# An MoE layer's end stage: mixing two experts' rows by transposes after a scaled sum, or by products with diagonal gate matrices

## The chip, the cores and the metric

The kernel runs on one core of a Trainium2 chip. A core has five engines with queues of their own: TensorE (PE in the profile; PEld is its weight loads), VectorE (DVE), ScalarE (ACT), GpSimd (POOL) and SyncE (SP), which here issues DMAs. The metric is the device time of one execution in microseconds (us).

## What is computed

A small language-model tower on 2048 tokens (8 x 256): embedding lookup, a linear attention layer, and a mixture-of-experts layer, each added to its input. The change is in the mixture. Sixteen experts (4 groups of 4) each have a hidden layer of 768; a token goes to the best expert of each of its two best groups, with a gate weight for each. In the reference:

```python
pg = softmax(x @ Wg + bg);      gw, gi = top_k(pg, 2)
pe = softmax(x @ We[g] + be);   ew, ei = top_k(pe, 1)
h  = gelu(x @ W1[g,e] + b1);    oe = h @ W2[g,e] + b2
grp = sum(oe[ei] * ew);         out = sum(grp[gi] * gw)
y = out @ Wp + bp
return (y - mean(y)) * rsqrt(var(y) + 1e-5) * gamma + beta
```

So the last part needs, for each token, the sum of two experts' rows by two weights, times a 192 x 192 matrix, and a layer norm.

## The kernel before, in words

Until about 75 us the kernel computes the embedding, the attention and the gates, and sorts the 4096 pairs of token and expert into tiles of 128 rows that share one expert. Then comes the expert loop, a step per tile. In step t GpSimd gathers the token rows of step t + 6 (`gather`, L499) and scatters the results of step t to their place in memory (`scatter`, L505); TensorE turns the rows (L1208), multiplies by W1 (L1221) and by W2 (L1234); ScalarE applies the gelu (L651); VectorE copies (L945, L972, L974). SyncE loads the experts' weights. The first 32 steps (FULL = 8 rounds of SLOTS = 4) always run. The loop over rounds 8 to 11, steps 32 to 47, asks in each step whether the tile exists (`used`); a dead step does nothing. In steps 4 to 19 GpSimd also adds `bet` to a tile of the residual `h2` (L532).

When the last scatter has landed, SyncE raises `moe_done`, and the end stage runs on 16 tiles of 128 tokens:

- SyncE (L434) loads for each of 8 pairs of tiles both experts' rows into `ys[:, k, i, :]` (k the expert, i the tile), one DMA for both k. It later stores each finished pair of tiles (L439).
- TensorE first issues nine filler products (`keep_busy`, L1195).
- ScalarE scales the first expert's row by its weight (`scaled`, L670). VectorE multiplies the second by its weight and adds (`mix`, L1004), into `mixw`, which beside the 192 sums holds 16 columns of weights per expert (for the experts' output bias) and a one.
- TensorE turns the mixed tile by two transposes (L1274, L1275), ScalarE copies them out of the accumulator banks (`turned_mix`, L540), and TensorE multiplies by the centred output matrix (`two`, L1042 and L1043; the turn of tile i + 1 goes ahead of the product of tile i).
- ScalarE squares the result with a running sum (`square`, L680).
- For groups of 4, 4, 4, 2 and 2 tiles (`GROUPS`) VectorE and ScalarE compute the inverse root of the variance (L1022, L686, L1030 to L1033); then VectorE scales each tile (`scaled_down`, L1010) and adds `h2` to each pair of tiles (L1015).

Each engine works off its own written order; semaphores hold the engines together. VectorE's order before: in turn i the mix of tile i, and one scaling of an older tile (two, after the last mix).

## Time and profile before

| what | before |
|---|---|
| median of 3 runs | 289.12 us |
| lowest and highest run | 287.26 and 291.41 us |
| the profiled execution | 289.36 us |
| its span, first to last instruction | 287.5 us |
| TensorE, VectorE, ScalarE, GpSimd busy | 243.6, 131.6, 117.3, 124.8 us |

The profile shows one execution. Its time is 1.86 us longer than its span; the rest lies around the span. An instruction on TensorE is shown in two parts, a weight load (LDWEIGHTS) and a product (MATMUL), and a float32 product that isn't a transpose as two of each: these are called records here. The end of a TensorE record is modelled, so records that overlap in the pipeline are best read by their starts. The granted clock is that of TensorE, 1.00 for 2.4 GHz and 0.50 for 1.2 GHz. "x3" counts the instructions that a row merges; in brackets stands the idle time before them and what ended it.

### The profile page before, as it was taken

The page shows a single profiled execution, that of the slowest core. Times are in us where ns is not written, and L with a number is a line of the kernel's source. Part 1 is how long each engine was busy: PE and PEld are TensorE (multiplying, and loading weights), DVE is VectorE, ACT ScalarE, POOL GpSimd, SP SyncE. Part 2 cuts the span into 40 slices and gives each one's busy share as a digit, 9 for nine tenths or more (in the row PEclk, how much of TensorE's full clock was granted, in tenths as well). Part 3 has the DMA queues.
Part 4 walks back from the last instruction along what each step waited for, and adds up shares of the span by engine and source line. Part 5 has one row for each costly group of instructions (what it writes and reads, how often), then busy time and mean ns, then how long its engine had stood idle before and what let it go on. Part 6 is the DMA issues. An engine that isn't in the chain of part 4 may idle for free.

```text
span 287.5 us, 8710 instructions
## 1 busy us (share of the span) xinstructions
PE 243.6 (85%) x3013; PEld 225.9 (79%) x3013; DVE 131.6 (46%) x491; ACT 117.3 (41%) x436; POOL 124.8 (43%) x152
## 2 busy tenths in 40 slices
PE   7899995305789799999999999999999999758960
PEld 7677763003679799999999999999999999756740
DVE  7627888898262243223313322331332232304795
ACT  3435556506024242442443344244334334408960
POOL 5775550750533254575566556445544541210000
PEclk9979999555569999999999999999999999979996
DMA  4410442234999994888538238695299120039022
GB/s 79 81 29 11 111 112 56 67 99 98 226 237 216 220 248 154 183 221 212 167 98 204 68 99 202 150 239 154 73 245 233 60 71 27 27 117 337 29 84 108
DMA packets 55034, 39.20 MB, mean 136 GB/s; under 512 B 30130, under 2 KB 52164, under 8 KB 55012
## 3 DMA queue, kind: packets, MB, share of 16 engines
q1 hardware_dynamic: 50004, 26.51, 39.6%
q0 software_dynamic: 5008, 12.43, 15.1%
q8 instruction: 10, 0.16, 0.2%
q14 instruction: 12, 0.10, 0.1%
HBM read 30.36 MB, written 8.55 MB: 135 GB/s over the span
## 4 chain that ended last, share of the span: by engine, by line
PE 55%; issue 15%; DVE 11%; POOL 7%; ACT 7%; DMA 4%; POOLq 0%; SPq 0%; DVEq 0%; ACTq 0%
PE pA L1221 21%; PE pY L1234 18%; POOL y_rows L505 3%; POOL xg L499 3%; PE pY L1141 2%; PE pA L1157 2%; PE pX L1208 2%; DVE ys L1010 2%; PE pY L1142 2%; ACT ys L642 2%; DVE ys L1015 2%; DMA ys<-y_rows 2%; DMA xg<-x_rows,token_of 1%; PE pY L1165 1%; PE pY L1085 1%
## 5 line engine op out<-in xcount | busy, mean ns | idle before, releaser
L651 ACT ACTIVATE hT<-pA,b_s 128x128 f32<-128x128 f32 x234 | 64.6, 375 | 112.5 <-PE pA L1221 112.5
L1221 PE MATMUL pA<-xs,W_s 64*128 64x128 f32 x1404 | 90.1, 279 | 3.0 <-issue 2.2
L1221 PEld LDWEIGHTS pA<-xs,W_s 64*128 64x128 f32 x1404 | 84.7, 192 | 3.5 <-issue 3.5
L1234 PE MATMUL pY<-W_s,hT 64*128 64x192 f32 x936 | 83.8, 323 | 1.0 <-DVE yo L974 1.0
L1234 PEld LDWEIGHTS pY<-W_s,hT 64*128 64x128 f32 x936 | 76.5, 187 | 1.1 <-issue 1.1
L505 POOL DMA_INDIRECT y_rows<-yo,dest_of x39 | 38.6, 990 | 76.7 <-DVE yo L974 76.7
L972 DVE COPY yo<-pY 128x192 f32<-128x192 f32 x39 | 13.9, 358 | 110.0 <-PE pY L1234 110.0
L499 POOL DMA_INDIRECT xg<-x_rows,token_of x41 | 39.9, 974 | 22.8 <-issue 8.9
L945 DVE COPY xs<-pX 128x192 f32<-128x192 f32 x82 | 25.3, 350 | 9.3 <-PE pX L1208 6.3
L462 POOL TENSOR_SCALAR x<-h,mu,rs 128x192 f32<-128x192 f32 x16 | 16.5, 1038 | 17.7 <-DVEq L842 9.5
L1208 PEld LDWEIGHTS pX<-ident,xg 64*128 64x128 f32 x246 | 16.3, 142 | 2.9 <-issue 2.9
L449 POOL DMA_INDIRECT emb<-n_L_tok_embed_table_dram,ids x16 | 15.3, 958 | 6.6 <-issue 4.6
L1208 PE MATMUL pX<-ident,xg 64*128 64x64 f32 x246 | 15.9, 226 | 2.3 <-DMA xg<-x_rows,token_of 1.4
L974 DVE TENSOR_TENSOR yo<-pY,yo 128x192 f32<-128x192 f32 x39 | 13.9, 357 | 1.4
L1004 DVE SCALAR_TENSOR_TENSOR mixw<-ys,wk 128x192 f32<-128x192 f32 x16 | 6.6, 418 | 12.2 <-ACT ys L670 12.0
L1195 PE MATMUL pA<-ident 128*128 128x128 f32 x36 | 8.1, 420 | 3.9 <-SPq L433 3.9
L1195 PEld LDWEIGHTS pA<-ident 128*128 128x128 f32 x36 | 7.6, 322 | 4.2 <-SPq L433 4.2
L670 ACT ACTIVATE ys<-ys,wk 128x192 f32<-128x192 f32 x16 | 7.1, 450 | 9.0 <-DMA ys<-y_rows 9.0
L532 POOL TENSOR_TENSOR h<-h,bet 128x192 f32<-128x192 f32 x16 | 9.7, 603 | 0.4
L1141 PE MATMUL pY<-PT,lowT 128*128 128x212 f32 x32 | 9.2, 368 | 0.4 <-ACT bb L540 0.4
L1142 PE MATMUL pY<-bb,lT 128*128 128x212 f32 x32 | 8.3, 342 | 0.0
L549 ACT ACT_TABLE_LOAD x6 | 7.7, 1283 | 1.1 <-issue 1.1
(241 smaller groups left out, 263.4 us busy)
## 6 DMA issues: line engine op xcount, KB each, us to landing
W_s<-in_L_ffn_W_dram SPq DMA_DIRECT2D x30, 288.0 KB, 4.2
W_s<-in_L_ffn_W_dram SPq DMA_DIRECT2D x15, 576.0 KB, 7.3
x_rows<-x SPq DMA_DIRECT2D x16, 192.0 KB, 2.7
ys<-y_rows SPq DMA_DIRECT2D x8, 384.0 KB, 6.0
out_dram<-ys SPq DMA_DIRECT2D x8, 192.0 KB, 1.9
xg<-x_rows,token_of POOLq DMA_INDIRECT x41
y_rows<-yo,dest_of POOLq DMA_INDIRECT x39
emb<-n_L_tok_embed_table_dram,ids POOLq DMA_INDIRECT x16, 2.5
```

Of the source, the lines that this page charges most:

```text
L449: pool.indirect_dma_start(emb[:, i, :], None, table, bass.IndirectOffsetOnAxis(ap=ids[:, i:i + 1].bitcast(U32), axis=0)).then_inc(gathered ...
L462: ins = pool.tensor_scalar(x2[:, i, 0:D], h2[:, i, :], mu2[:, i:i + 1], rs2[:, i:i + 1], ALU.subtract, ALU.mult)
L499: pool.indirect_dma_start(xg[u][:, :], None, x_rows, bass.IndirectOffsetOnAxis(ap=token_of[:, t:t + 1].bitcast(U32), axis=0)).then_inc(tok ...
L505: pool.indirect_dma_start(y_rows, bass.IndirectOffsetOnAxis(ap=dest_of[:, t:t + 1].bitcast(U32), axis=0), yo[u][:, :], None).then_inc(sent ...
L651: ins = nc.scalar.activation(hT[v][:, j * P:(j + 1) * P], units(v, j), ACT.Gelu, bias=b1_s[u][:, j:j + 1])
L945: ins = V.tensor_copy(xs[v][:, :, n * DR:(n + 1) * DR], pX[n][:, 0:D].rearrange("p (g t) -> p g t", g=DG))
L1141: pe.matmul(ps_o[:, c, :], lowT[:, b, :], PT[:, c, :], start=True, stop=False)
L1142: mm = pe.matmul(ps_o[:, c, :], lT[:, q, c * P:(c + 1) * P], bb[:, q, :], start=False, stop=True)
L1195: pe.matmul(scratch, ident[:, :], ident[:, :], start=True, stop=True)
L1208: mm = pe.transpose(pX[n][:, g * DR:(g + 1) * DR], xg[u][rows, g * P:(g + 1) * P], ident[rows, rows])
L1221: mm = pe.matmul(units(v, n * HB + j), W1_s[u][rows, g, j * P:(j + 1) * P], xs[v][rows, g, :], start=(g == 0 and j == 0), stop=(g == DG - ...
L1234: mm = pe.matmul(pY[n][:, 0:D], hT[v][rows, j * P:(j + 1) * P], W2_s[u][rows, j, :], start=(j == 0), stop=(j == HC - 1))
```

## The change

The scaling and the mix go. In their place TensorE multiplies each expert's rows, as the loaded weights, by a diagonal matrix of the gate weights: this turns the rows, scales them, and adds the two experts in the accumulator bank at once. GpSimd builds the 32 diagonal matrices (2 experts x 16 tiles, 128 x 128 each) in steps 4 to 31 of the expert loop. The experts' one-hot choices are copied behind the rows in `ys` (columns 192 to 207) before the loop, so the same products make the bias columns; the row of ones is preset. The results go to `x2`, not into `ys`. The loads are split by expert, 16 DMAs instead of 8. Dead steps of TensorE's loop issue two filler products, and 12 instead of 9 stand after the loop. ScalarE takes the roots straight from the sums (scale and bias in the instruction), at the turn where the squares of the group are done; VectorE's order of the end stage is written anew, by groups.

```diff
@@ -199,8 +199,8 @@
         inv = sb("inv", [P, 4, ST])
         token_of = sb("token_of", [P, STP], I32)
         dest_of = sb("dest_of", [P, ST], I32)
-        mixw = sb("mixw", [P, NT, D + EX + 1])
-        wsel = sb("wsel", [P, NT, EX])
+        diag = sb("diag", [P, K, NT, P])
+        root_eps = sb("root_eps", [P, 1])
 
         xg = [sb(f"xg{u}", [P, ROW]) for u in range(SLOTS)]
         xs = [sb(f"xs{u}", [P, DG, P]) for u in range(2)]
@@ -210,7 +210,7 @@
         hT = [sb(f"hT{u}", [P, H]) for u in range(2)]
         yo = [sb(f"yo{u}", [P, D]) for u in range(SLOTS)]
 
-        ys = sb("ys", [P, K, NT, D])
+        ys = sb("ys", [P, K, NT, D + EX])
         room = ys[:, 0, :, :].rearrange("p i d -> p (i d)").bitcast(F16)
         hot_lane = room[:, 0:K * NT * P].rearrange("p (m l) -> p m l", l=P)
         hot_tile = room[:, K * NT * P:K * NT * (P + ST)].rearrange("p (m t) -> p m t", t=ST)
@@ -220,7 +220,7 @@
         mixT_r = sb("mixT_r", [DR + EX + 1, 2, P])
         idle = sb("idle", [P, 8])
         warm = sb("warm", [P, P])
-        fin = ys[:, 0, :, :]
+        fin = x2[:, :, :]
 
 
         pA = [ctx.enter_context(nc.psum_tensor(f"pA{u}", [P, 1024], F32)) for u in range(2)]
@@ -263,7 +263,7 @@
             return banks[i // 2 % 6][:, i % 2 * D:(i % 2 + 1) * D]
 
         GROUPS = [(0, 4), (4, 8), (8, 12), (12, 14), (14, 16)]
-        ROOT_AT = {hi + 4: (g, lo, hi) for g, (lo, hi) in enumerate(GROUPS)}
+        ROOT_AT = {hi + 2: (g, lo, hi) for g, (lo, hi) in enumerate(GROUPS)}
 
         ids_in = sem("ids_in")
         gathered = [sem(f"gathered{b}") for b in range(B)]
@@ -296,6 +296,7 @@
         resid = sem("resid")
         tok_in = [sem(f"tok_in{u}") for u in range(SLOTS)]
         w1_in = [sem(f"w1_in{u}") for u in range(SLOTS)]
+        wk_known, diag_done, choice_in = sem("wk_known"), sem("diag_done"), sem("choice_in")
         w2_in = [sem(f"w2_in{u}") for u in range(SLOTS)]
         sent = [sem(f"sent{u}") for u in range(SLOTS)]
         xs_mm, xs_ev, up_mm, gelu_done, down_mm, y_ev = (sem(n) for n in (
@@ -303,8 +304,8 @@
         w1_free, w2_free = sem("w1_free"), sem("w2_free")
         moe_done, y_half, pe_passed = sem("moe_done"), sem("y_half"), sem("pe_passed")
         ys_in = [sem(f"ys_in{b}") for b in range(B)]
-        y1w, mix_done, mixT_mm, mixT_ev, proj_mm, fin_done, fin_out = (sem(n) for n in (
-            "y1w", "mix_done", "mixT_mm", "mixT_ev", "proj_mm", "fin_done", "fin_out"))
+        mixT_mm, mixT_ev, proj_mm, fin_done, fin_out = (sem(n) for n in (
+            "mixT_mm", "mixT_ev", "proj_mm", "fin_done", "fin_out"))
         var3, sd3, squared, z_done, centred = (sem(n) for n in ("var3", "sd3", "squared", "z_done", "centred"))
 
         W1_e = W1.rearrange("g e d h -> (g e) d h")
@@ -432,8 +433,8 @@
                 sp.wait_ge(sent[u], (used + (SLOTS - 1 - u)) // SLOTS * 16)
             sp.sem_inc(moe_done, 1)
             for b in range(B):
-                sp.dma_start(ys[:, :, CB * b:CB * b + CB, :].rearrange("p k i d -> p k (i d)"),
-                             y_load[:, :, CB * b:CB * b + CB, :].rearrange("k p i d -> p k (i d)")).then_inc(ys_in[b], 16)
+                for k in range(K):
+                    sp.dma_start(ys[:, k, CB * b:CB * b + CB, 0:D], y_load[k, :, CB * b:CB * b + CB, :]).then_inc(ys_in[b], 16)
             for b in range(B):
                 sp.wait_ge(fin_done, b + 1)
                 sp.dma_start(out_b[b], fin[:, CB * b:CB * b + CB, :]).then_inc(fin_out, 16)
@@ -528,6 +529,14 @@
                 else:
                     with pool.If(used > t):
                         scatter(t)
+                if SLOTS <= t < FULL * SLOTS:
+                    if t == SLOTS:
+                        pool.wait_ge(wk_known, 1)
+                    span = (FULL - 1) * SLOTS
+                    for n in range(K * NT * (t - SLOTS) // span, K * NT * (t - SLOTS + 1) // span):
+                        k, i = n // NT, n % NT
+                        pool.tensor_scalar(diag[:, k, i, :], ident[:, :], wk[:, k, i:i + 1], 1.0, ALU.mult,
+                                           ALU.mult).then_inc(diag_done, 1)
                 if SLOTS <= t < SLOTS + NT:
                     pool.tensor_tensor(h2[:, t - SLOTS, :], h2[:, t - SLOTS, :], bet[:, :], ALU.add).then_inc(resid, 1)
             for u in range(SLOTS):
@@ -665,31 +674,26 @@
 
             load_table(ACT.Sqrt)
 
-            def scaled(i):
-                act.wait_ge(ys_in[i // CB], 16)
-                nc.scalar.activation(ys[:, 0, i, :], ys[:, 0, i, :], ACT.Copy, scale=wk[:, 0, i:i + 1]).then_inc(y1w, 1)
-
             def turned_mix(j):
                 act.wait_ge(mixT_mm, j + 1)
                 at_least(act, proj_mm, j - 1)
                 copy(mixT_m[:, j % 2, :], pX[j % 2][:, 0:P])
-                copy(mixT_r[:, j % 2, :], pX[j % 2][0:DR + EX + 1, P:2 * P], mixT_ev)
+                copy(mixT_r[0:DR + EX, j % 2, :], pX[j % 2][0:DR + EX, P:2 * P], mixT_ev)
 
             def square(i):
                 act.wait_ge(proj_mm, i // 2 * 2 + 2)
-                nc.scalar.activation(ys[:, 1, i, :], ps_y(i), ACT.Square, accum_out=ss3[:, i:i + 1]).then_inc(squared, 1)
-
-            for i in range(NT + 5):
+                nc.scalar.activation(ys[:, 1, i, 0:D], ps_y(i), ACT.Square, accum_out=ss3[:, i:i + 1]).then_inc(squared, 1)
+
+            for i in range(NT + 3):
+                if i < NT:
+                    turned_mix(i)
                 if i in ROOT_AT:
                     g, lo, hi = ROOT_AT[i]
-                    act.wait_ge(var3, g + 1)
-                    nc.scalar.activation(sd3_s[:, lo:hi], ve3[:, lo:hi], ACT.Sqrt).then_inc(sd3, 1)
-                if i < NT:
-                    scaled(i)
+                    act.wait_ge(squared, hi)
+                    nc.scalar.activation(sd3_s[:, lo:hi], ss3[:, lo:hi], ACT.Sqrt, bias=root_eps[:, 0:1],
+                                         scale=0.25 / D).then_inc(sd3, 1)
                 if 2 <= i < NT + 2:
-                    turned_mix(i - 2)
-                if 4 <= i < NT + 4:
-                    square(i - 4)
+                    square(i - 2)
 
         @block.vector
         def _(dve):
@@ -708,8 +712,9 @@
             nc.vector.memset(ones[:, :], 1.0)
             nc.vector.memset(carry[:, :, :], 1.0)
             nc.vector.memset(unit[:, :], 1.0)
+            nc.vector.memset(root_eps[:, :], 0.25 * EPS)
+            nc.vector.memset(mixT_r[DR:DR + EX + 1, :, :], 1.0)
             nc.vector.memset(idle[:, :], 1.0).then_inc(idle_set, 1)
-            nc.vector.memset(mixw[:, :, D + EX:D + EX + 1], 1.0)
             nc.vector.memset(mean_w[:, :], 1.0 / D)
             link(nc.vector.memset(lh[:, :, :, RANK:R1], 1.0))
             nc.vector.memset(carry[:, :, 0:1], 0.0)
@@ -955,14 +960,12 @@
                 link(V.tensor_tensor(wg_[:, :, :], group, pmax[:, :, 1:C], ALU.mult))
                 link(V.tensor_reduce(wk[:, k, :], wg_[:, :, :], AX.X, ALU.add))
                 link(V.tensor_tensor(wk[:, k, :], wk[:, k, :], gw, ALU.mult))
+            dve.sem_inc(wk_known, 1)
 
             turned(1, 1)
 
             for k in range(K):
-                V.tensor_tensor(placed[:, k, :, :], sel[:, k, :, :],
-                                wk[:, k, :].unsqueeze(2).to_broadcast([P, NT, EX]), ALU.mult)
-            link(V.tensor_copy(wsel[:, :, :], sel[:, 0, :, :]))
-            link(V.tensor_tensor(mixw[:, :, D:D + EX], placed[:, 0, :, :], placed[:, 1, :, :], ALU.add))
+                V.tensor_copy(ys[:, k, :, D:D + EX], sel[:, k, :, :]).then_inc(choice_in, 1)
 
             def body(t, u, i):
                 v = u % 2
@@ -999,11 +1002,6 @@
 
             dve.wait_ge(resid, NT)
 
-            def mix(i):
-                dve.wait_ge(y1w, i + 1)
-                V.scalar_tensor_tensor(out=mixw[:, i, 0:D], in0=ys[:, 1, i, :], scalar=wk[:, 1, i:i + 1],
-                                       in1=ys[:, 0, i, :], op0=ALU.mult, op1=ALU.add).then_inc(mix_done, 1)
-
             def scaled_down(i):
 
                 dve.wait_ge(proj_mm, i + 1)
@@ -1014,25 +1012,28 @@
                     dve.wait_ge(z_done, i + 1)
                     V.tensor_tensor(fin[:, tiles, :], fin[:, tiles, :], h2[:, tiles, :], ALU.add).then_inc(fin_done, 1)
 
-            pending = []
-            for i in range(NT + 5):
-                if i in ROOT_AT:
-                    g, lo, hi = ROOT_AT[i]
-                    dve.wait_ge(squared, hi)
-                    V.tensor_scalar(ve3[:, lo:hi], ss3[:, lo:hi], 0.25 / D, 0.25 * EPS, ALU.mult, ALU.add).then_inc(var3, 1)
-                if i < NT:
-                    mix(i)
-                for j in pending[0:2 if i >= NT else 1]:
+            def roots_of(g, lo, hi, older):
+
+                tiles = slice(lo, hi)
+                dve.wait_ge(squared, hi)
+                link(V.tensor_scalar(ve3[:, tiles], ss3[:, tiles], 0.25 / D, 0.25 * EPS, ALU.mult, ALU.add))
+                for j in older[0:2]:
                     scaled_down(j)
-                pending = pending[2 if i >= NT else 1:]
-                if i in ROOT_AT:
-                    dve.wait_ge(sd3, g + 1)
-                    link(V.reciprocal(rs3[:, lo:hi], sd3_s[:, lo:hi]))
-                    link(V.tensor_tensor(tn3[:, lo:hi], rs3[:, lo:hi], ve3[:, lo:hi], ALU.mult))
-                    link(V.tensor_tensor(tn3[:, lo:hi], tn3[:, lo:hi], sd3_s[:, lo:hi], ALU.add))
-                    link(V.reciprocal(rs3[:, lo:hi], tn3[:, lo:hi]))
-                    pending = pending + list(range(lo, hi))
-            for j in pending:
+                dve.wait_ge(sd3, g + 1)
+                link(V.reciprocal(rs3[:, tiles], sd3_s[:, tiles]))
+                for j in older[2:3]:
+                    scaled_down(j)
+                link(V.tensor_tensor(tn3[:, tiles], rs3[:, tiles], ve3[:, tiles], ALU.mult))
+                for j in older[3:4]:
+                    scaled_down(j)
+                link(V.tensor_tensor(tn3[:, tiles], tn3[:, tiles], sd3_s[:, tiles], ALU.add))
+                link(V.reciprocal(rs3[:, tiles], tn3[:, tiles]))
+
+            older = range(0)
+            for g, (lo, hi) in enumerate(GROUPS):
+                roots_of(g, lo, hi, older)
+                older = range(lo, hi)
+            for j in older:
                 scaled_down(j)
 
         @block.tensor
@@ -1189,9 +1190,9 @@
                 mm = pe.matmul(ps_inv, hot_lane[:, m, :], hot_tile[:, m, :], start=(m == 0), stop=(m == K * NT - 1))
             mm.then_inc(inv_mm, 1)
 
-            def keep_busy(scratch):
-
-                for _ in range(BUSY):
+            def keep_busy(scratch, count=BUSY):
+
+                for _ in range(count):
                     pe.matmul(scratch, ident[:, :], ident[:, :], start=True, stop=True)
 
 
@@ -1263,16 +1264,25 @@
                         with pe.If(used > i * SLOTS + u + 1):
                             next_up(i * SLOTS + u, u, i)
                         down(i * SLOTS + u, u, LOAD2 * (i + 1))
+                    with pe.Else():
+                        keep_busy(pA[1][:, 0:P], 2)
 
 
             pe.wait_ge(moe_done, 1)
-            keep_busy(pA[1][:, 0:P])
+            keep_busy(pA[1][:, 0:P], 12)
             for i in range(NT + 1):
                 if i < NT:
-                    pe.wait_ge(mix_done, i + 1)
+                    if i == 0:
+                        pe.wait_ge(choice_in, K)
+                        pe.wait_ge(diag_done, K * NT)
+                    pe.wait_ge(ys_in[i // CB], 16 * K)
                     at_least(pe, mixT_ev, i - 1)
-                    pe.transpose(pX[i % 2][:, 0:P], mixw[:, i, 0:P], ident[:, :])
-                    pe.transpose(pX[i % 2][0:DR + EX + 1, P:2 * P], mixw[:, i, P:D + EX + 1], ident[:, :]).then_inc(mixT_mm, 1)
+                    for k in range(K):
+                        pe.matmul(pX[i % 2][:, 0:P], ys[:, k, i, 0:P], diag[:, k, i, :], start=(k == 0), stop=(k == K - 1))
+                    for k in range(K):
+                        mm = pe.matmul(pX[i % 2][0:DR + EX, P:2 * P], ys[:, k, i, P:D + EX], diag[:, k, i, :],
+                                       start=(k == 0), stop=(k == K - 1))
+                    mm.then_inc(mixT_mm, 1)
                 if i >= 1:
                     j = i - 1
                     if j == 0:
```

TensorE, around the end of the expert loop and the first two tiles, before (`pX` and `pY` are accumulator banks; L1195 the fillers):

```order
L1259 COMPARE_AND_BRANCH
L1195 MATMUL pA<-ident 128x128 x9
L1274 MATMUL pX<-ident,mixw 128x128
L1275 MATMUL pX<-ident,mixw 81x128
L1274 MATMUL pX<-ident,mixw 128x128
L1275 MATMUL pX<-ident,mixw 81x128
L1042 MATMUL pY<-Wp_m,mixT_m 128x192
L1043 MATMUL pY<-Wp_r,mixT_r 128x192
```

TensorE at the same place now (L1196 are the fillers, first those of a dead step, then those after the loop):

```order
L1262 UNCONDITIONAL_BRANCH
L1196 MATMUL pA<-ident 128x128 x2
L1267 UNCONDITIONAL_BRANCH
L1260 REGISTER_ALU
L1260 COMPARE_AND_BRANCH
L1196 MATMUL pA<-ident 128x128 x12
L1281 MATMUL pX<-diag,ys 128x128 x2
L1283 MATMUL pX<-diag,ys 80x128 x2
L1281 MATMUL pX<-diag,ys 128x128 x2
L1283 MATMUL pX<-diag,ys 80x128 x2
L1043 MATMUL pY<-Wp_m,mixT_m 128x192
L1044 MATMUL pY<-Wp_r,mixT_r 128x192
```

Two transposes a tile have become four products; the projection of a tile still follows the turn of the next.

VectorE, from the start of the group of tiles 12 and 13 to the start of the last group, before (`ve`, `rs`, `tn` are the steps of the root):

```order
L1022 TENSOR_SCALAR ve<-ss 128x2
L1010 SCALAR_TENSOR_TENSOR ys<-pA,rs,gam 128x192 x2
L1015 TENSOR_TENSOR ys<-ys,h 128x384
L1030 RECIPROCAL rs<-sd_s 128x2
L1031 TENSOR_TENSOR tn<-rs,ve 128x2
L1032 TENSOR_TENSOR tn<-tn,sd_s 128x2
L1033 RECIPROCAL rs<-tn 128x2
L1010 SCALAR_TENSOR_TENSOR ys<-pY,rs,gam 128x192 x2
L1015 TENSOR_TENSOR ys<-ys,h 128x384
L1022 TENSOR_SCALAR ve<-ss 128x2
```

VectorE at the same place now:

```order
L1019 TENSOR_SCALAR ve<-ss 128x2
L1008 SCALAR_TENSOR_TENSOR x<-pA,rs,gam 128x192 x2
L1013 TENSOR_TENSOR x<-x,h 128x384
L1023 RECIPROCAL rs<-sd_s 128x2
L1008 SCALAR_TENSOR_TENSOR x<-pA,rs,gam 128x192
L1026 TENSOR_TENSOR tn<-rs,ve 128x2
L1008 SCALAR_TENSOR_TENSOR x<-pA,rs,gam 128x192
L1013 TENSOR_TENSOR x<-x,h 128x384
L1029 TENSOR_TENSOR tn<-tn,sd_s 128x2
L1030 RECIPROCAL rs<-tn 128x2
L1019 TENSOR_SCALAR ve<-ss 128x2
```

The group's root now has all four tiles of the group before between its steps, and a group's own tiles are scaled only after the next group's squares.

## Rows read from the trace of the kernel before

**Rows 1.** Busy time by stretch: PE, PEld, DVE, ACT, POOL, clock, DMA share, GB/s

```profile
251.00:255.00 4.00, 0.06 (x3) 0.01 (x1) 0.72 (x2) 0.00 (x0) 0.97 (x1) 1.00 0.08 27
255.00:260.00 5.00, 4.07 (x20) 3.83 (x20) 0.65 (x2) 0.96 (x3) 0.00 (x0) 0.66 0.77 241
260.00:272.00 12.00, 10.93 (x65) 9.10 (x64) 6.96 (x23) 10.81 (x52) 0.00 (x0) 1.00 0.50 180
272.00:287.50 15.50, 5.78 (x32) 4.61 (x32) 12.16 (x43) 5.86 (x32) 0.00 (x0) 0.84 0.25 90
```

**Rows 2.** Timeline, start of the end stage: start, duration, engine, line, operation

```profile
254.99 3.91 PE L1195 MATMUL pA<-ident 128*128 128x128 f32 x18 [3.94 <-SPq L433]
255.00 3.99 SPq L435 DMA_DIRECT2D ys<-y_rows  x8
258.78 0.80 ACT L670 ACTIVATE ys<-ys,wk 128x192 f32<-128x192 f32 x2 [8.70 <-DMA ys<-y_rows]
...
259.82 0.33 PE L1274 MATMUL pX<-ident,mixw 128*128 128x128 f32 x1 [0.93 <-DVE mixw L1004]
```

**Rows 3.** Busy time of one microsecond among the fillers

```profile
256.00:257.00 1.00, 1.00 (x6) 1.00 (x6) 0.00 (x0) 0.00 (x0) 0.00 (x0) 0.50 0.85 117
```

**Rows 4.** Timeline of PE, one tile without a gap, and the 16th turn

```profile
262.48 0.27 PE L1274 MATMUL pX<-ident,mixw 128*128 128x128 f32 x1
262.60 0.27 PE L1275 MATMUL pX<-ident,mixw 128*81 128x128 f32 x1
262.70 0.49 PE L1042 MATMUL pY<-Wp_m,mixT_m 128*128 128x192 f32 x2
263.03 0.49 PE L1043 MATMUL pY<-Wp_r,mixT_r 81*128 81x192 f32 x2
...
276.08 0.33 PE L1274 MATMUL pX<-ident,mixw 128*128 128x128 f32 x1
```

**Rows 5.** Timeline of DVE, tail of the end stage

```profile
278.06 0.74 DVE L1010 SCALAR_TENSOR_TENSOR ys<-pA,rs,gam 128x192 f32<-128x192 f32 x2
278.84 0.56 DVE L1015 TENSOR_TENSOR ys<-ys,h 128x384 f32<-128x384 f32 x1
279.32 0.16 DVE L1022 TENSOR_SCALAR ve<-ss 128x2 f32<-128x2 f32 x1
...
283.69 0.17 DVE L1033 RECIPROCAL rs<-tn 128x2 f32<-128x2 f32 x1
283.89 0.74 DVE L1010 SCALAR_TENSOR_TENSOR ys<-pY,rs,gam 128x192 f32<-128x192 f32 x2
284.67 0.56 DVE L1015 TENSOR_TENSOR ys<-ys,h 128x384 f32<-128x384 f32 x1
```

**Rows 6.** Timeline of PE, fillers of the program's first microseconds

```profile
6.17 0.72 PE L1049 MATMUL pX<-ident 128*128 128x128 f32 x5
```

**Rows 7.** Timeline of ACT, one tile of the end stage

```profile
263.35 0.26 ACT L540 ACTIVATE mixT_m<-pX 128x128 f32<-128x128 f32 x1
...
263.87 0.21 ACT L680 ACTIVATION_READ_ACCUMULATOR ys<-pY 128x1 f32 x1
```

**Rows 8.** Groups of POOL: busy us, mean ns of one, idle before

```profile
L505 POOL DMA_INDIRECT y_rows<-yo,dest_of x39 | 38.6, 990 | 76.7 <-DVE yo L974 76.7
L462 POOL TENSOR_SCALAR x<-h,mu,rs 128x192 f32<-128x192 f32 x16 | 16.5, 1038 | 17.7 <-DVEq L842 9.5 <-DVEq L854 8.2
L532 POOL TENSOR_TENSOR h<-h,bet 128x192 f32<-128x192 f32 x16 | 9.7, 603 | 0.4
```

**Rows 9.** Timeline of POOL, steps with and without the addition

```profile
135.02 1.00 POOL L505 DMA_INDIRECT y_rows<-yo,dest_of  x1 [1.44 <-DVE yo L974]
...
139.22 1.00 POOL L505 DMA_INDIRECT y_rows<-yo,dest_of  x1 [1.43 <-DVE yo L974]
...
240.46 0.98 POOL L505 DMA_INDIRECT y_rows<-yo,dest_of  x1 [3.21 <-DVE yo L974]
244.65 0.97 POOL L505 DMA_INDIRECT y_rows<-yo,dest_of  x1 [3.21 <-DVE yo L974]
```

## The prediction

> **What bounds the kernel now.** I read the busy time by stretch first, then the timeline of the end stage, engine by engine, and last the groups of GpSimd's loop work. The change touches almost only the end stage, so the reader should first see how that stage is built. From 251 to 255 TensorE is busy 0.06 us of 4 [rows 1]: its last expert product ends at 251.06, and until 255 the last rows are still being written out. Then nine filler products run, 18 records in 3.91 us, or 0.217 us each [rows 2], while the granted clock is 0.50, that is 1.2 GHz [rows 3]. They end as the first rows land: ScalarE's first scaling starts at 258.78, and TensorE's first turn at 259.82, after VectorE's first mix [rows 2].
>
> From there to the end three engines share the work. Between 260 and 272, ScalarE is busy 10.81 us of 12 and TensorE 10.93, at full clock [rows 1]. TensorE's share, though, is mostly overlap of pipelined records: where it runs without a gap, the four parts of a tile start at 262.48, 262.60, 262.70 and 263.03. So two turns take 0.22 us, half a projection 0.33 and the whole 0.65, together 0.87 [rows 4]. The 16 tiles need 13.9 us of that, but the 16th turn starts at 276.08 [rows 4], 16.26 after the first, or 1.08 us a tile. ScalarE sets this pace: beside the copies and squares it makes a scaling for each tile, two of them in 0.80 us [rows 2]. After 272 VectorE is the busy one, 12.16 us of 15.5 [rows 1], and finishes the tiles it could not finish earlier; its last addition ends at 284.67 + 0.56 = 285.23 [rows 5], and the span ends at 287.5 [rows 1].
>
> **The change part by part.**
>
> *TensorE's products.* Sixteen pairs of turns go, sixteen sets of four products by a diagonal matrix come. A turn is one record (x1); a product of float32 is two (x2, as the projection's rows show) [rows 4]. A 192-column record takes 0.33 / 2 = 0.163 us. For a 128-column float32 record at full clock with a full weight load the trace has the early fillers: five records in 0.72 us, of which one lasts 0.27 as a turn does [rows 4, 6], so (0.72 - 0.27) / 4 = 0.11 us from one to the next. Four products are 8 records, 8 x 0.111 = 0.89 us in place of 0.22. A tile then needs 0.89 + 0.65 = 1.54 us, over the 1.08 that the stage takes now: TensorE becomes the bound, and is dense. From below, a record could cost 0.055 (a product as cheap per tile as a turn pair); from above 0.217, the rate at 1.2 GHz [rows 2]. I take 0.111, the row of the same shape.
>
> A rule of the Trainium skill stands against this value. Its page "TensorE: Matmul & The Clock Gate", section "The mechanism" (of packing small matmuls), says that a weight load runs beside earlier products only where it uses other rows of the array. By that rule no load here would be hidden, since all 128 rows are used. The early fillers also use all rows, and follow each other at 0.11 us, so the trace does not agree.
>
> *ScalarE and VectorE in the stage.* The 16 scalings and the 16 mixes go. What ScalarE keeps per tile runs from 263.35 to the end of the square's sum at 264.08, 0.73 us [rows 7]; that fits into 1.54, so neither engine delays TensorE. This saving is real work, but it lies beside TensorE's longer tile and buys nothing there.
>
> *The start.* The wait goes straight from the rows' landing to TensorE, without the scaling and the mix: 259.82 - 258.78 = 1.04 us earlier [rows 2]. Each load is split in two, and the first tiles need both halves, the same 384 KB. Eight issues took 3.99 us, 0.5 each [rows 2]; the second half is issued at 255.5, 0.5 later than the whole was. Bounds: 258.7, as before, or 259.3, later by that issue. I take 258.9, since the same bytes are moved. Later pairs come each 1.0 us and are used each 3.1, so the 8 us of issuing hide.
>
> *The fillers.* There are 39 live steps [rows 8] of the loop's 48, so nine dead ones, each with two products now: 36 records x 0.111 = 4.0 us, about the hole from 251.06 to 255. If the clock stays at 2.4 GHz, the 12 products that follow take 24 x 0.111 = 2.7 us, to 257.7, and cost nothing. If it drops as before, they take 24 x 0.217 = 5.2, to 260.2, and delay the start by 1.3.
>
> *VectorE's tail.* The new order puts the roots of a group of tiles ahead of the scaling of the group before it. From the rows of the tail: two scalings and their addition take 278.06 to 279.32, 1.26 us; a linked small step takes 283.69 to 283.89, 0.20 [rows 5]. A group with four older tiles is 5 x 0.20 + 2 x 1.26 = 3.5 us; the last, with two older tiles, 5 x 0.20 + 1.26 = 2.3, then its own pair 0.78 + 0.56 = 1.3.
>
> *GpSimd in the loop.* 32 diagonal matrices in 28 steps, two in four of them. A tensor-scalar of 192 columns took 1038 ns, an addition 603 [rows 8]; for 128 columns I estimate 1038 x 128 / 192 = 0.69 us, between 0.40 and 1.04. GpSimd still idles 1.43 in a step that holds an addition [rows 9], so even two fit. What stands behind them is the next gather, which is six steps early. I cost this at nothing; if the cover failed, the loop would stretch by what exceeds 1.43.
>
> A second rule speaks against that: the page "SBUF — State Buffer" of the Trainium skill, section "SBUF: two separate sides", says that GpSimd and VectorE can lock each other out for a whole instruction. The trace bears it out little: with a 0.60 us addition on GpSimd a step lasts 139.22 - 135.02 = 4.20 us, without it 244.65 - 240.46 = 4.19 [rows 9].
>
> *The rest* (a few presets at the start, two copies for four operations before the loop, the branch around the fillers) I cost at nothing, within half a microsecond either way: TensorE is what the loop waits for, and the pieces are small beside its 4.2 us step.
>
> **The sum.** Start 258.9. TensorE turns tile k+1 ahead of projecting tile k, so the 14th tile is turned after 14 x 0.89 + 12 x 0.65 = 20.3 us: 279.2. Its copies, and behind them the square of tile 11, add 0.17 for the pipeline and 0.77 on ScalarE: 280.1. There VectorE starts the third group, 3.5 us, and is not free of it before the fourth is ready (TensorE's last turn is at 258.9 + 16 x 0.89 + 14 x 0.65 = 282.2, its square at 283.2): so 3.5 + 3.5 + 2.3 + 1.3 = 10.6 without a gap, 290.7. From the last addition's end at 285.23 the old span ran 2.28 us on [rows 5]; so does the new: 293.0. The profiled execution of before has 289.36 us beside a span of 287.5, 1.86 outside it. 293.0 + 1.86 = 294.9 us, 5.5 us or 1.9% above that execution; the median of the three runs, 289.12, lies 0.24 below that execution and they spread over 4.15 us.
>
> **The rivals.**
> *The clock is low at the start*: the dead steps don't fill the hole, the granted clock falls at 255 as it did, and the start moves to 260.2: 296.2 us. For it: the old drop came after a hole of 3.9 us. Against: 4.0 us of products now stand there.
> *The weight load is not hidden*: each record waits for its own load. Taking the upper bound of 0.217 a record, a tile is 2.39 us, third group at 258.9 + 14 x 1.74 + 12 x 0.65 + 0.94 = 292.0, end 306.8. Against it stand the fillers, whose loads are as large [rows 6]. It is what the rule of the Trainium skill's page "TensorE: Matmul & The Clock Gate" would make of the time.
> *The two engines collide in the loop*: each diagonal matrix puts its 0.69 us on the step: 22 us, 317. It decides only if VectorE's copies have no slack; the equal steps with and without the addition speak against it [rows 9]. It is the rule of the Trainium skill's page "SBUF — State Buffer" at its worst.
> *Not slower*: a product costs what a turn costs, 0.11 for both its records, because the array takes the diagonal's zeros or the second pass for free. Tile 4 x 0.111 + 0.65 = 1.09; third group at 258.9 + 14 x 0.444 + 12 x 0.65 + 0.94 = 273.9, then 10.6 + 2.28 + 1.86: 288.6 us. It decides from a record under 0.06. Against it: every float32 product of the trace has two records.
> *VectorE's backlog vanishes*: scalings without mixes between them run faster, and the end follows the last square (283.5 + 1.0 = 284.5, then 0.2 + 1.26 + 0.8 + 1.3 + 2.28 + 1.86): 292.2.
>
> **How the numbers follow.** Forecast 0.70, low clock 0.10, unhidden load 0.04, collision 0.02, not slower 0.05, no backlog 0.05, and 0.04 for a gain that I do not see. A measurement of this kernel can tell about 2% from no change, and 2% above 289.1 is 294.9, the forecast itself. What I have left out (semaphore steps, small stalls) is more often a loss than a gain, and still the forecast sits on the line, so its 0.70 splits into 0.34 slower and 0.36 same. With low clock, load and collision, slower is 0.50; with the last two rivals, same is 0.46; faster is 0.04. The range holds the forecast with the start between 258.7 and 260.2 and a record between 0.10 and 0.13, and reaches to the rival without backlog: 291.5 to 298.5.
>
> **What would show it.** In the changed profile: products at 0.11 us a record without idle time, first at about 259 and 24.6 us long; ScalarE idle half the stage; VectorE without a gap from about 280 to the end; clock 1.00 from 251 on. The prediction is wrong if a tile takes under 1.3 us or over 1.8, or if VectorE waits after 283.

## The result, and the profile after

The changed kernel takes 297.64 us, median of 10 runs (292.16 to 306.46), beside 290.62 us of the kernel before (10 runs, 287.26 to 294.31). The ratio, from runs that no disturbance lengthened, is 1.0188 with a 95% interval of 1.0109 to 1.0267: slower by about 5.5 us, with the 2% that a measurement can tell inside the interval. The forecast was 294.9 us, 5.5 us above the execution it started from, in a range of 291.5 to 298.5. The profiled execution took 293.61 us, its span 291.8.

Single executions differ in when the end stage begins, so I compare that stage by itself: from the issue of the first row load to the end of the span. Before, this is 287.5 - 255.00 = 32.5 us [rows 1, 2]; after, 291.8 - 253.98 = 37.8, so 5.3 us more. Busy time by stretch of the changed kernel, columns as in [rows 1] (us of the stretch, PE, PEld, DVE, ACT, POOL, clock, DMA share, GB/s):

```profile
251.00:255.00 4.00, 4.00 (x39) 4.00 (x38) 0.14 (x1) 0.00 (x0) 0.97 (x1) 1.00 0.07 25
255.00:260.00 5.00, 4.96 (x43) 4.79 (x42) 0.00 (x0) 0.87 (x4) 0.00 (x0) 1.00 0.90 258
260.00:272.00 12.00, 12.00 (x96) 12.00 (x95) 0.85 (x5) 6.31 (x32) 0.00 (x0) 1.00 0.47 156
272.00:284.00 12.00, 10.16 (x77) 9.70 (x76) 8.40 (x28) 6.77 (x34) 0.00 (x0) 1.00 0.18 66
284.00:291.80 7.80, 0.00 (x0) 0.00 (x0) 4.72 (x17) 0.00 (x0) 0.00 (x0) 0.58 0.28 102
```

The hole from 251 to 255, where TensorE had 0.06 us of work, is full, and the granted clock is 1.00 (2.4 GHz) where it fell to 0.50. From 260 to 272 TensorE is busy without a gap, ScalarE half the time (6.31 of 12, 10.81 before). The timeline of the same kernel, first TensorE (start, duration, engine, line, operation):

```profile
250.19 6.96 PE L1196 MATMUL pA<-ident 128*128 128x128 f32 x60
257.20 0.68 PE L1281 MATMUL pX<-diag,ys 128*128 128x128 f32 x4
...
261.23 0.61 PE L1281 MATMUL pX<-diag,ys 128*128 128x128 f32 x4
261.67 0.60 PE L1283 MATMUL pX<-diag,ys 128*80 128x128 f32 x4
262.11 0.49 PE L1043 MATMUL pY<-Wp_m,mixT_m 128*128 128x192 f32 x2
262.44 0.49 PE L1044 MATMUL pY<-Wp_r,mixT_r 81*128 81x192 f32 x2
262.77 0.61 PE L1281 MATMUL pX<-diag,ys 128*128 128x128 f32 x4
...
281.67 0.49 PE L1044 MATMUL pY<-Wp_r,mixT_r 81*128 81x192 f32 x2
```

SyncE's issue of the row loads, and VectorE's last groups, in the same view:

```profile
253.98 8.08 SPq L437 DMA_DIRECT2D ys<-y_rows  x16
```

```profile
278.52 0.17 DVE L1019 TENSOR_SCALAR ve<-ss 128x4 f32<-128x4 f32 x1 [2.66 <-ACT ys L685]
...
282.04 0.17 DVE L1019 TENSOR_SCALAR ve<-ss 128x2 f32<-128x2 f32 x1
...
285.53 0.17 DVE L1019 TENSOR_SCALAR ve<-ss 128x2 f32<-128x2 f32 x1
...
287.77 0.74 DVE L1008 SCALAR_TENSOR_TENSOR x<-pY,rs,gam 128x192 f32<-128x192 f32 x2
288.55 0.56 DVE L1013 TENSOR_TENSOR x<-x,h 128x384 f32<-128x384 f32 x1
```

These answer to [rows 2, 4, 5]. A tile starts at 261.23 and the next at 262.77: 1.54 us, of which the eight product records take 0.88, 0.11 each. The sixty filler records end at 257.15, and the first product by a diagonal matrix starts at 257.20, 3.22 us after the first load's issue. VectorE waits for squares until 278.52, and from there has no gap to 289.11. GpSimd's new work among its groups, and then two loop steps of its timeline ([rows 8, 9] before):

```profile
L538 POOL TENSOR_SCALAR diag<-ident,wk 128x128 f32<-128x128 f32 x32 | 12.2, 384 | 1.1
```

```profile
117.42 1.00 POOL L506 DMA_INDIRECT y_rows<-yo,dest_of  x1 [0.99 <-DVE yo L977]
118.45 0.38 POOL L538 TENSOR_SCALAR diag<-ident,wk 128x128 f32<-128x128 f32 x1
118.81 0.59 POOL L541 TENSOR_TENSOR h<-h,bet 128x192 f32<-128x192 f32 x1
...
121.61 0.99 POOL L506 DMA_INDIRECT y_rows<-yo,dest_of  x1 [0.99 <-DVE yo L977]
```

A diagonal matrix takes 0.384 us, and GpSimd still idles 0.99 us before each scatter. The step is 121.61 - 117.42 = 4.19 us, as it was.

### The profile page after: what moved, and what is told of

It reads as the page before. It is cut to its first block, busy times and chain, and to the rows that moved or that the text cites. A ratio compares the mean times of both kernels' runs of the same rounds, so it can differ in the third digit from the quotient of the medians.

```text
span 291.8 us, 9012 instructions
## 1 busy us (share of the span) xinstructions
PE 252.9 (87%) x3151; PEld 238.6 (82%) x3151; DVE 125.1 (43%) x474; ACT 113.9 (39%) x420; POOL 138.5 (47%) x184
## 4 chain that ended last, share of the span: by engine, by line
PE 79%; DVE 8%; ACT 5%; issue 3%; DMA 2%; POOL 1%; DVEq 0%; POOLq 0%; ACTq 0%
PE pA L1222 28%; PE pY L1235 26%; PE pX L1209 3%; PE pA L1196 2%; PE pX L1281 2%; PE pA L1158 2%; PE pY L1142 2%; PE pX L1283 2%; PE pY L1143 2%; DMA xg<-x_rows,token_of 2%; ACT ys L651 2%; DVE x L1008 1%; PE pY L1166 1%; PE pY L1086 1%; DVE x L1013 1%
## 5 line engine op out<-in xcount | busy, mean ns | idle before, releaser
L500 POOL DMA_INDIRECT xg<-x_rows,token_of x41 | 42.1, 1027 | 21.3 <-DVE token_of L936 8.7
L463 POOL TENSOR_SCALAR x<-h,mu,rs 128x192 f32<-128x192 f32 x16 | 16.4, 1036 | 18.0 <-DVEq L847 10.1
L538 POOL TENSOR_SCALAR diag<-ident,wk 128x128 f32<-128x128 f32 x32 | 12.2, 384 | 1.1
L549 ACT ACTIVATE mixT_m<-pX 128x128 f32<-128x128 f32 x16 | 4.4, 277 | 18.6 <-PE pX L1283 18.6
L1196 PE MATMUL pA<-ident 128*128 128x128 f32 x78 | 11.2, 312 | 0.0
L1196 PEld LDWEIGHTS pA<-ident 128*128 128x128 f32 x78 | 10.7, 224 | 0.2 <-issue 0.2
L1019 DVE TENSOR_SCALAR ve<-ss 128x4 f32<-128x4 f32 (+1 forms) x5 | 0.8, 170 | 21.8 <-ACT ys L685 21.7
L1281 PE MATMUL pX<-diag,ys 128*128 128x128 f32 x64 | 9.8, 275 | 0.0
L1283 PE MATMUL pX<-diag,ys 128*80 128x128 f32 x64 | 9.6, 273 | 0.0
```

Of the source, the lines that this page charges most:

```text
L463: ins = pool.tensor_scalar(x2[:, i, 0:D], h2[:, i, :], mu2[:, i:i + 1], rs2[:, i:i + 1], ALU.subtract, ALU.mult)
L500: pool.indirect_dma_start(xg[u][:, :], None, x_rows, bass.IndirectOffsetOnAxis(ap=token_of[:, t:t + 1].bitcast(U32), axis=0)).then_inc(tok ...
L1196: pe.matmul(scratch, ident[:, :], ident[:, :], start=True, stop=True)
L1281: pe.matmul(pX[i % 2][:, 0:P], ys[:, k, i, 0:P], diag[:, k, i, :], start=(k == 0), stop=(k == K - 1))
L1283: mm = pe.matmul(pX[i % 2][0:DR + EX, P:2 * P], ys[:, k, i, P:D + EX], diag[:, k, i, :], start=(k == 0), stop=(k == K - 1))
```

## The experiments

The yardstick for the profiles is the stage as defined above: 32.5 us before, 37.8 after. Where no ratio is given, a version ran once. The diffs are excerpts: `...` and a comment stand for lines left out.

**One expert's products only** (the second expert's rows are left out of the mix).

```diff
-for k in range(K):   # both product loops of the end stage
+for k in range(1):
...
```

> The changed kernel, but TensorE multiplies only the first expert's rows by its diagonal matrix; the second expert is left out of the mix. Measured is the end stage, from the issue of the first load of rows to the span's end: 32.5 us before, 37.8 us in the changed kernel. Theory (TensorE's 8 records per tile set the pace, and VectorE's third group starts after 14 such tiles): a tile falls from 1.54 to about 1.09 us, the third group starts 14 x 0.44 = 6.2 us earlier, end stage about 31.6 us. Rival (VectorE's new order or its waits set the end, whatever TensorE does): tile shorter, end stage still 37 us or more.

Measured: 287.54 us; stage 285.7 - 253.17 = 32.5 us. Timeline of TensorE:

```profile
256.38 0.46 PE L1281 MATMUL pX<-diag,ys 128*128 128x128 f32 x2
...
258.83 0.49 PE L1281 MATMUL pX<-diag,ys 128*128 128x128 f32 x2 [0.26 <-DMA ys<-y_rows]
...
260.03 0.38 PE L1281 MATMUL pX<-diag,ys 128*128 128x128 f32 x2
...
261.12 0.39 PE L1281 MATMUL pX<-diag,ys 128*128 128x128 f32 x2
```

A tile now takes 261.12 - 260.03 = 1.09 us instead of 1.54, and 5.3 us go, 0.9 less than the theory had it. Fourteen tiles are turned before VectorE's third group, which would be 14 x 0.45 = 6.3 us; TensorE, now faster, loses the rest at the start, where it waits for the second pair of rows (0.26 us at 258.83) and for ScalarE's first copies. From VectorE's third group to the end it is 285.7 - 272.47 = 13.2 us, as in the changed kernel (291.8 - 278.52 = 13.3). So TensorE's products are the bound, as forecast; half of them already cost the whole difference.

**Groups of two, scaled at once**: the changed products with eight groups of roots, each scaled right behind its own root.

```diff
-GROUPS = [(0, 4), (4, 8), (8, 12), (12, 14), (14, 16)]
+GROUPS = [(lo, lo + 2) for lo in range(0, 16, 2)]
...
+                for j in range(lo, hi):   # in roots_of, behind its last step
+                    scaled_down(j)
...
```

> The changed kernel with eight groups of two tiles, each scaled as soon as its own roots are there, and ScalarE's root right behind the group's last square. Theory (the tail behind TensorE's last product is VectorE's backlog of older tiles): the end follows the last square, 25.7 us after the first product, by 0.35 + 0.8 + 1.34 + 2.28 = 4.8 us; first product to end 30.5 us in place of 34.6, end stage 33.7 in place of 37.8, ratio to the kernel before about 1.005. Rival (eight root chains in place of five cost VectorE what the order saves): first product to end 34 us or more, ratio 1.015 to 1.02.

Measured: 294.96 us, ratio 1.0122 (1.0066 to 1.0179); stage 295.3 - 260.75 = 34.55, so 0.85 above the theory, with a ratio between the theory's and the rival's. The last row of TensorE in the timeline, and VectorE's end:

```profile
288.42 0.49 PE L1036 MATMUL pY<-Wp_r,mixT_r 81*128 81x192 f32 x2
```

```profile
288.28 0.17 DVE L1019 TENSOR_SCALAR ve<-ss 128x2 f32<-128x2 f32 x1 [0.55 <-ACT ys L685]
...
290.72 0.16 DVE L1019 TENSOR_SCALAR ve<-ss 128x2 f32<-128x2 f32 x1
...
292.49 0.56 DVE L1013 TENSOR_TENSOR x<-x,h 128x384 f32<-128x384 f32 x1
```

TensorE's last part starts 288.42 - 260.75 = 27.67 us after the first load's issue, the same as in the changed kernel (281.67 - 253.98 = 27.69). What follows it is 6.9 us in place of 10.1: VectorE waits for squares up to 288.28 and has no backlog. So 3.25 us of the 37.8 came from the larger groups together with roots taken ahead of older tiles' scalings. This run changes both, and the place of ScalarE's root too, so it doesn't say how much each of them costs.

**Without the fillers of the dead steps.**

```diff
-                    with pe.Else():
-                        keep_busy(pA[1][:, 0:P], 2)
```

> The changed kernel without the two fillers in each dead step; the 12 fillers after the loop stay. Theory (the dead steps' fillers hold the clock at 2.4 GHz): the granted clock falls to 0.50 where the fillers start, as before, 24 records take 24 x 0.217 = 5.2 us instead of 2.8, the first product comes 5.2 us after the first load's issue instead of 3.2, end stage 39.8 us. Rival (the clock would stay up, or the rows land later than the fillers end): first product at 3.2 to 3.8 us, end stage 37.8 to 38.4.

Measured: 299.39 us; stage 297.5 - 258.64 = 38.9, 1.0 us more. TensorE's timeline and its clock by the microsecond:

```profile
258.62 4.56 PE L1196 MATMUL pA<-ident 128*128 128x128 f32 x24 [3.70 <-SPq L434]
262.98 0.66 PE L1279 MATMUL pX<-diag,ys 128*128 128x128 f32 x4
```

```profile
259.00:260.00 1.00, 1.00 (x11) 1.00 (x10) 0.00 (x0) 0.00 (x0) 0.00 (x0) 0.84 0.24 44
260.00:261.00 1.00, 1.00 (x6) 1.00 (x6) 0.00 (x0) 0.00 (x0) 0.00 (x0) 0.50 0.97 301
262.00:263.00 1.00, 1.00 (x7) 1.00 (x7) 0.00 (x0) 0.00 (x0) 0.00 (x0) 0.50 1.06 244
263.00:264.00 1.00, 1.00 (x10) 1.00 (x10) 0.00 (x0) 0.00 (x0) 0.00 (x0) 0.96 0.98 320
```

After a hole of 3.70 us the clock falls to 0.50 (1.2 GHz), the 24 records take 4.56 us, and the first product starts 4.34 us after the first load's issue, 1.1 later than in the changed kernel. So the fillers hold the clock here, and are worth that much. My 2.0 was too much, because about the first nine records still ran at full rate.

**Four products instead of twelve behind the loop.**

```diff
-            keep_busy(pA[1][:, 0:P], 12)
+            keep_busy(pA[1][:, 0:P], 4)
```

> The changed kernel with four products instead of twelve behind the loop; the dead steps keep theirs. Measure: from the issue of the first row load to the first product by a diagonal matrix, 3.2 us in the changed kernel, where the twelve had just ended. Theory (the landing of the rows sets the start): TensorE ends its fillers about 1.8 us earlier, idles until the rows land, and the first product comes 2.9 to 3.2 us after the issue; the clock may then fall and cost up to 1 us more, as it did without the fillers of the dead steps. Rival (the twelve fillers set the start): the first product comes 1.5 us or more earlier, at 1.7 us or less after the issue, and the stage is 36.3.

Measured: 302.35 us, but the stage is 300.5 - 262.75 = 37.75, the same; this execution began it 8.8 us later (262.75 and 253.98), and 6.1 of these are there already at GpSimd's first scatter (96.69 and 90.57), before the two kernels differ in anything. Timeline of TensorE:

```profile
258.96 5.18 PE L1196 MATMUL pA<-ident 128*128 128x128 f32 x44
265.95 0.68 PE L1281 MATMUL pX<-diag,ys 128*128 128x128 f32 x4 [1.81 <-DMA ys<-y_rows]
```

TensorE idles 1.81 us, waits for the rows, and starts 265.95 - 262.75 = 3.20 us after the first load's issue. The landing sets the start; that the twelve fillers end at that moment in the changed kernel is chance.

**The kernel before with the fillers alone** (the same Else branch, twelve products behind the loop).

> The kernel before with the change's fillers alone (two in each dead step, twelve after the loop); nothing else of the change. Measure: issue of the first row load to the end of the span, 32.5 us in the kernel before, 37.8 in the changed one. Theory (the whole loss is TensorE's four products a tile, and the fillers only keep the clock): the clock stays at 1.00 through the wait, the first turn comes about 0.5 to 1 us earlier because TensorE is no longer late, and the stage is 31.3 to 32.5, since ScalarE's scaling sets the pace. Rival (the fillers themselves cost something, by standing in the way of the last expert steps or of the rows): 33.5 or more. Second rival (the clock was the main loss of the kernel before): 30.0 or less.

Measured: 292.31 us; stage 290.3 - 256.86 = 33.4: neither range, and near the rival that the fillers cost something. TensorE's timeline and clock:

```profile
261.34 0.33 PE L1276 MATMUL pX<-ident,mixw 128*128 128x128 f32 x1 [1.51 <-DVE mixw L1004]
```

```profile
261.00:262.00 1.00, 0.66 (x4) 0.42 (x4) 0.78 (x3) 0.73 (x4) 0.00 (x0) 1.00 0.98 310
262.00:263.00 1.00, 0.71 (x4) 0.64 (x4) 0.63 (x2) 1.00 (x6) 0.00 (x0) 0.87 0.83 286
264.00:265.00 1.00, 1.00 (x5) 1.00 (x5) 0.00 (x0) 0.44 (x2) 0.00 (x0) 0.50 1.06 378
```

The first turn comes 4.5 us after the first load's issue (4.8 before), but TensorE then idles and runs with gaps, and the clock falls to 0.50 in the middle of the tiles, where before it had come back by 260 [rows 1]. Here the fillers gained nothing. From one execution, the 0.9 us of loss is no more than a hint.

**The gate weight folded into the root**: VectorE mixes by the ratio of the two weights, straight from the rows, ScalarE's scalings go, and the first weight goes into the bias column and the root's constant. Turns stay as before.

```diff
-                dve.wait_ge(y1w, i + 1)
-                V.scalar_tensor_tensor(out=mixw[:, i, 0:D], in0=ys[:, 1, i, :], scalar=wk[:, 1, i:i + 1],
+                dve.wait_ge(ys_in[i // CB], 16)
+                V.scalar_tensor_tensor(out=mixw[:, i, 0:D], in0=ys[:, 1, i, :], scalar=ratio[:, i:i + 1],
...
```

> The kernel before, with ScalarE's scaling taken away in another manner: the rows are mixed as y0 + (w1/w0) y1 by VectorE's one instruction, the row of ones holds 1/w0, the bias columns are divided by w0, and the variance's epsilon by w0 squared, so the layer norm gives the same. TensorE keeps its two transposes per tile. Theory (before, ScalarE's 1.08 us per tile set the pace; without the scaling it needs about 0.65, TensorE 0.87, and VectorE becomes the bound with 16 mixes at 0.34 to 0.42, 16 scalings at 0.37, 8 additions at 0.48 and 5 roots at 1.0, 20 to 21.5 us): end stage 3.8 + 20.7 + 2.3 = 26.8 us in place of 32.5, ratio to before about 0.98. Rival (ScalarE was busy but did not set the pace; the chain mix, turn, copy, project, square through five engines does): end stage 31 us or more, ratio 0.995 to 1.0.

Measured: 287.98 us, ratio 0.9885 (0.9839 to 0.9931), between the two forecasts. The stage of its profiled execution is 289.2 - 258.03 = 31.2 us, at the rival's edge; but with 290.97 us that execution is the longest of the six, so the 31.2 may be high. VectorE's last mixes before the first group, that group's start, and TensorE's clock meanwhile:

```profile
265.72 0.75 DVE L1000 SCALAR_TENSOR_TENSOR mixw<-ys,ratio 128x192 f32<-128x192 f32 x2 [1.26 <-DMA ys<-y_rows]
269.40 0.16 DVE L1018 SCALAR_TENSOR_TENSOR ve<-ss,eps_w 128x4 f32<-128x4 f32 x1 [2.94 <-ACT ys L676]
```

```profile
264.00:265.00 1.00, 1.00 (x5) 0.91 (x4) 0.46 (x2) 0.00 (x0) 0.00 (x0) 0.50 1.05 384
```

VectorE waited 2.94 us for the first group's squares and then had no gap but one of 0.27: a new bound, VectorE's 17.5 us.

**The folded weight with the fillers.**

> The earlier version in which the first gate weight is folded into the root (VectorE mixes by the ratio of the weights, no scaling on ScalarE, turns kept) with the change's fillers added, so that the clock should stay at 1.00 in the wait. Without them the stage took 31.2 us, and VectorE waited 2.9 us for the first group's squares, which TensorE made at half clock. Theory (that wait was the clock's, and behind it VectorE has 17.5 us of work without a gap): the first group starts about 8.5 us after the first load's issue, so 8.5 + 17.5 + 2.3 = 28.3 us for the stage, 4.2 below the kernel before; ratio to the kernel before about 0.985. Rival (the clock is not what held the first group, but the rows' landing): the stage stays at 30.5 to 31.2, ratio 0.99 to 1.0.

Measured: 286.67 us, ratio 0.9867 (0.9808 to 0.9926); stage 285.0 - 255.37 = 29.6, between the two. VectorE's first group, and TensorE's clock meanwhile:

```profile
263.05 0.75 DVE L1000 SCALAR_TENSOR_TENSOR mixw<-ys,ratio 128x192 f32<-128x192 f32 x2 [0.40 <-DMA ys<-y_rows]
265.26 0.16 DVE L1018 SCALAR_TENSOR_TENSOR ve<-ss,eps_w 128x4 f32<-128x4 f32 x1 [1.47 <-ACT ys L676]
```

```profile
262.00:264.00 2.00, 2.00 (x16) 1.93 (x15) 1.40 (x4) 1.70 (x10) 0.00 (x0) 1.00 1.05 381
```

The clock stays at 1.00 and half of the wait is gone; the group starts 9.9 us after the issue (11.4 without the fillers), not 8.5, and the 17.5 and 2.3 behind it came as expected. In these two executions the clock was part of the cause. In the time it doesn't show: the two ratios, 0.9885 and 0.9867, lie inside each other's intervals. What is left of the wait is not the landing of later rows, though the mixes still wait for them (0.40 us at 263.05): TensorE meanwhile works without a gap at full clock, and the squares wait for its products.

**The folded weight, GpSimd making seven of the eight last additions.**

```diff
+            for b in range(B - 1):   # GpSimd, behind its loop
+                tiles = slice(CB * b, CB * b + CB)
+                pool.wait_ge(z_done, CB * b + CB)
+                pool.tensor_tensor(fin[:, tiles, :], fin[:, tiles, :], h2[:, tiles, :], ALU.add).then_inc(fin_pool, 1)
...
```

> The version with the folded gate weight and the fillers, and GpSimd, idle in the end stage, makes the last additions of all pairs but the eighth (7 of 8). Theory (VectorE is the bound, and an addition costs it 0.48 us): 7 x 0.48 = 3.4 us less VectorE work, so the stage falls from 28.3 to 25 to 26 us, and the ratio to the kernel before is about 0.975. Rival (GpSimd and VectorE lock each other out, or GpSimd's addition of 384 columns is so slow that the output waits for it): VectorE's own operations get longer by a third or more, or the last output leaves later, and the stage is at 28.3 or more.

Measured: 290.78 us, ratio 1.000 (0.9959 to 1.0041); stage 287.5 - 254.30 = 33.2. The timeline of GpSimd and of VectorE, then GpSimd's closing instruction at line 87 (durations in ns, start), and last what SyncE's queue waited for there (us, times, longest):

```profile
268.59 0.99 POOL L543 TENSOR_TENSOR ys<-ys,h 128x384 f32<-128x384 f32 x1 [0.76 <-DVE ys L1014]
```

```profile
268.63 0.97 DVE L1037 TENSOR_TENSOR tn<-rs,ve 128x4 f32<-128x4 f32 x1
269.64 0.16 DVE L1038 TENSOR_TENSOR tn<-tn,sd_s 128x4 f32<-128x4 f32 x1
```

```profile
L87 POOLq DRAIN  x1: 8964/8964/8964, 278.3 to 278.3; - x1
```

```profile
SPq L87 <- PEq L87: 3.9, 1, 3.9
```

The rival's place, but two mechanisms. VectorE's small step with two inputs from SBUF, 0.16 us otherwise, lasts until GpSimd's addition ends. And GpSimd's drain, an instruction at the end of the program, runs from 278.3 to 287.3, past the last output. SyncE waits there for 3.9 us; the view names TensorE's queue (PEq) for it, but by 283.6 all engines' drains except GpSimd's are over.

**GpSimd making only the first four** separates the two.

> The version with the folded gate weight and the fillers, with GpSimd making the additions of the first four pairs only, instead of seven. With seven the stage took 33.2 us though VectorE ended 0.5 us earlier than without: GpSimd's closing drain ended 8.0 us after its last addition and everything waited for it, and five of VectorE's small steps took up to 0.97 us instead of 0.16 while GpSimd added. Theory (the drain, and nothing else, held the end): GpSimd ends its last addition about 5 us earlier, its drain is over before the output has landed, and the stage is 28.9 to 30.0; the small steps that fall into an addition are still long. Rival (the work of GpSimd itself slows the stage, not when it ends): 31 us or more.

Measured: 287.92 us; stage 285.8 - 256.10 = 29.7. The drain of the same kind:

```profile
L88 POOLq DRAIN  x1: 8967/8967/8967, 274.8 to 274.8; - x1
```

It ends at 283.8, before the output has landed, and 3.5 us are back: the drain had held the end. What four additions take off VectorE, the steps that wait behind them give back: its last addition ends 283.49 - 256.10 = 27.4 us after the first load's issue, as it does without GpSimd's help (282.74 - 255.37 = 27.4).

**Three groups of roots in place of five**, folded weight and fillers.

```diff
-GROUPS = [(0, 4), (4, 8), (8, 12), (12, 14), (14, 16)]
+GROUPS = [(0, 4), (4, 10), (10, 16)]
```

> The version with the folded gate weight and the fillers, its five groups of roots made into three (tiles 0 to 3, 4 to 9, 10 to 15). Stage so far 29.6 us from the issue of the first row load to the end of the span, VectorE without a gap in its last 17.5 us. Theory (VectorE's work is the bound; a group costs it five linked small steps of 0.20 us): two groups fewer save 2.0 us, held back to 1.1 if the last group of six has to wait for the last square, so the stage is 27.6 to 28.5 and the ratio to the kernel before 0.980 to 0.985. Rival (larger groups start later and leave VectorE idle for as much as they save): 29.6 or more, ratio 0.987 or more.

Measured: 285.70 us, ratio 0.9856 (0.9801 to 0.9912); stage 282.9 - 254.98 = 27.9, inside the theory's range. It has the shortest stage of all versions and keeps of the change only its fillers. Its time is 1.4% below the kernel before: the interval is clear of no change, but the gain is under the 2% that a measurement can tell, and the time doesn't separate it from the version with five groups.

## Why the prediction was right

By its own steps, in the profiled execution, whose span came to 291.8 where the sum gave 293.0:

- *A record of 0.111 us, a tile of 1.54.* Measured 0.11 and 1.54. (The lower bound beside it, 0.055, is worded wrongly: at that rate four products cost 0.44 us, one turn's 0.11 each, not the 0.22 of the pair.) This step carried the forecast, and the experiment with half the products shows that it is the bound: at 1.09 a tile the stage is back at 32.5.
- *The rule of the Trainium skill against it* ("TensorE: Matmul & The Clock Gate", section "The mechanism"), by which, as I read it, no weight load here would be hidden: the products run as the fillers did, and that rival (306.8) is refuted by the same rows. I read it too narrowly: the same section also names a background weight buffer whose loads are pulled ahead of earlier products.
- *The start*, 258.9 or 3.9 us after the first load's issue: measured 3.22, below both of the bounds that I gave (258.7 and 259.3, or 3.7 and 4.3 after the issue). The mis-sized term is the landing: ScalarE's first scaling came 3.78 us after the issue [rows 2], and I took the split load to be no faster. In the versions with whole loads VectorE's first mix came 3.52 to 3.73 us after it, where nothing else was in the way (258.50 - 254.98 in the last version). Landing in two halves was 0.3 to 0.5 us quicker.
- *The fillers*: 36 records fill the hole, the clock stays at 1.00, the 24 behind them cost nothing. Right. The rival with the low clock, 1.3 us, was measured at 1.1 by taking the fillers away.
- *The third group*, start + 21.2: measured 278.52 - 257.20 = 21.3. *The tail*, 10.6 without a gap: 289.11 - 278.52 = 10.6. The rival in which VectorE's backlog vanishes did not happen, though the change could have had it: with groups of two, scaled at once, the tail is 3.25 us shorter.
- *From the last addition to the end*, 2.28: measured 2.7. *ScalarE half idle, both savings worth nothing*: right.
- *GpSimd hidden*: right, with a diagonal matrix at 0.384 us, just below my interval of 0.40 to 1.04; the step stays at 4.19 and the collision (317 us) did not come. The reason that I gave does not hold, though. The equal steps with and without the addition [rows 9] could show nothing: in the kernel before none of the 16 additions in the loop runs at the same time as an instruction of VectorE. In the changed kernel, of 48 additions and diagonal matrices, one pair of matrices does (timelines of VectorE and GpSimd):

```profile
223.22 0.62 DVE L950 COPY xs<-pX 128x192 f32<-128x192 f32 x2 [1.17 <-issue]
223.37 0.73 POOL L538 TENSOR_SCALAR diag<-ident,wk 128x128 f32<-128x128 f32 x2
```

  Both are as long as elsewhere (0.61 and 0.73). So the two engines hardly meet there, and that the collision stayed away is luck as far as the prediction goes. The rule of the Trainium skill's page "SBUF — State Buffer" is not wrong for that. Its section "Who interferes with whom" limits it: an instruction of VectorE with two inputs from SBUF collides with one of GpSimd that reads SBUF, and VectorE's others outside its two-port modes do not. The trace of the version where GpSimd added during the end stage agrees: VectorE's step with two SBUF inputs took 0.97 us instead of 0.16.

Added up: the loads' issue 1.0 us earlier than in the execution before, the landing 0.7 quicker, the rest 0.5 later: 1.2 us under the forecast. The issue's place says nothing on the change, since it moves by several us from one execution to the next. So it is luck that the absolute time came this near; the median of the ten runs is 297.64. The stage's 5.3 us against a forecast of 5.5 is the step that counts. The chances were also placed right: 1.0188 lies at the 2% where I had split them, and this number of runs doesn't settle on which side.

Where did the saved work go? ScalarE lost 16 scalings and VectorE 16 mixes, and both only idle longer. TensorE took the work over with eight records a tile for two, and so became the bound: its last part starts 27.7 us after the first load's issue, not 278.13 - 255.00 = 23.1 as in the kernel before, 4.6 of the 5.3 us; the remaining 0.7 are the tail. TensorE's last row in the kernel before:

```profile
278.13 0.49 PE L1043 MATMUL pY<-Wp_r,mixT_r 81*128 81x192 f32 x2
```

The folded weight removes the scaling without giving it to anyone, and takes 1.2 to 1.4% off, less than the 2% that a measurement can tell.

## What to carry to other kernels

Before work is moved to another engine, count what a tile costs there in records and compare it with the pace that the stage has now: 1.54 us against 1.08 decided this case before any detail did. Work that can be folded into a constant or a root that is computed anyway is better gone than moved. A grouping and an order that hide a latency on an engine with time to spare can lengthen the tail where that engine works behind a late producer: here by 3.25 us.
